# The first attention's probabilities transposed by the DMA engines

## The chip, the cores and the metric

One Trainium2 chip, all 8 cores. Each core runs the same program on its own share: 4 of the 32 sequences (256 query rows), with the context of all sequences as keys and values of the first attention. The cores do not exchange anything. The time is the device time of the slowest core, in microseconds; a profile shows the slowest core of one execution.

## The reference, cut to what matters

Four blocks follow each other: attention, feed-forward, attention, feed-forward, each with a residual. The change lies in the first attention alone:

```python
def _L0_xattn_ref(x, cond, Wq, bq, Wkv, bkv, Wp, bp):
    q = (x @ Wq + bq).reshape(1, B * N, H, hd)            # B*N = 2048 rows, H = 16, hd = 16
    kv = (cond @ Wkv + bkv).reshape(1, -1, 2, H, hd)
    ...
    q = _fq_sym(q, axis=-1)                               # 8-bit steps per row
    k = _fq_sym(k, axis=-1)
    v = _fq_sym(v, axis=2)
    attn = jnp.einsum('bhqd,bhkd->bhqk', q, k)
    attn = jax.nn.softmax(attn.astype(jnp.float32), axis=-1)
    attn = _fq_unsigned(attn, axis=-1)                    # round(p / (max / 255)), 0 to 255
    out = jnp.einsum('bhqk,bhkd->bhqd', attn, v)
    ...
    return out @ Wp + bp
```

All 2048 query rows attend to all 2048 context rows, in every head. The quantised probabilities are whole numbers from 0 to 255, so a byte holds each.

## The kernel before

The program is written out by hand for each engine (PE, DVE, ACT, POOL, and SP, which only issues DMAs). It is a row of blocks with a barrier of all engines between them: `l0_keys_values`, `l0_attention`, `l0_project_ffn`, `l1_attention_ffn`. Inside a block each engine runs its own list in program order, and semaphores order the engines among each other.

`l0_attention` makes N0 = 32 steps, n = 0 to 31: 16 heads by 2 tiles of 128 query rows. One step handles 128 query rows by 2048 keys:

- PE multiplies queries by keys (`score`, line 943), in two halves c of 1024 columns. The halves go round SLOTS = 3 PSUM buffers `ps_s`.
- DVE multiplies each half by the negative query step and finds the least (`scale`, line 997) into `neg_scores` (NEGS = 3 buffers); `row_bias` (line 1002) makes the bias of a step from its two minima. It stands behind the first half of the next step.
- ACT takes the exponential and writes bytes (`exp`, line 1026) into `probs`, 128 x 2048 uint8 (BUFS = 4).
- The weighing needs the keys on the partitions. So the bytes are transposed in pairs, as 1024 two-byte words: PE makes eight 128 x 128 transposes into the one PSUM buffer `ps_w` (`turn`, line 953), and `move_words` copies them into `words` (WORD_BUFS = 3): every third step by DVE (line 917), the others by ACT (line 919). The last step has no copy into `words`.
- POOL spreads the bytes of `words` to bf16 in `probsT` (line 1065, BUFS = 4); for the last step DVE and ACT do half each (lines 1017, 1039).
- PE weighs the values with them in 16 matmuls (`weigh`, line 967), five steps behind the scores, and the transposes stand three steps behind.

Beside this the stage prepares the second attention (`L1Prepare`): SP issues 13 weight loads in one go at its start (`load`, lines 755 to 766); `compress` on PE behind step 3; a mask on POOL ahead of step 20 (lines 776 to 780); and in three steps POOL converts a weight (line 1057). POOL issues two more weight loads, and DVE sums groups of them (line 635) behind the last scores. At the end stand `spread` on PE, `group_scales` and `rotate_keys` on DVE and `move` on ACT. `share` (line 1194) is DVE's first instruction in the next block.

## Time and profile before

| | |
|---|---|
| time, median of 3 runs | 288.01 us (287.12 to 290.27) |
| the profiled execution | 288.48 us, span of its slowest core 286.7 us |
| spans of the 8 cores | 281.4 to 286.7 us |
| busy over the span | PE 208.7 us (73%), DVE 244.3 (85%), ACT 168.6 (59%), POOL 164.3 (57%) |
| 72.4 to 172.4 us, about the attention | PE 72.5 us, DVE 94.4, ACT 89.6, POOL 72.3; granted clock 0.88 |

Times in the profile are microseconds from the span's start, on the slowest core, core 3. "Granted clock" is the share of TensorE's full 2.4 GHz: 1.00 is 2.4 GHz and 0.50 is 1.2 GHz. A busy PE is not PE at its peak, since matmuls are pipelined and their ends modelled; where the pace of PE matters, starts are taken from starts.

### The profile page before, as it was taken

What the parts mean: (1) busy time and instruction counts of PE and PEld (TensorE: products, weight loads), DVE (VectorE), ACT (ScalarE), POOL (GpSimd) and SP (SyncE); (2) the same over time, 40 slices, a digit from 0 to 9 for tenths busy, and PEclk for the clock granted to TensorE, in tenths of its full rate; (3) what the DMA queues carried; (4) which work ended last, traced back from release to release, by engine and by line L of the source; (5) the groups of instructions that cost most, each with busy time, mean ns of one, the idle gap of its engine ahead of it and who ended that gap; (6) DMA issues with size and microseconds to landing.
All of it is one profiled execution on the core that took longest, in us unless ns stands there. A gap on an engine that the chain in (4) does not pass through costs nothing. (4 is left out here: it accounts for less than half of the span.)

```text
span 286.7 us, 4967 instructions; the slowest of 8 cores (281.4 to 286.7 us)
## 1 busy us (share of the span) xinstructions
PE 208.7 (73%) x1903; PEld 139.7 (49%) x1903; DVE 244.3 (85%) x488; ACT 168.6 (59%) x196; POOL 164.3 (57%) x105
## 2 busy tenths in 40 slices
PE   0758977957487688576659698755327799899995
PEld 0645663547144445344335476311125589766474
DVE  0669999998898999999999989999998875956886
ACT  1023856786799899999998963433640343356310
POOL 6002773552426788799887669997692096581000
PEclk9999997987977987999997789965555999999999
DMA  4889600000499982000000003000000000000001
GB/s 92 132 178 360 206 3 0 0 2 0 51 135 208 250 257 83 0 2 0 2 0 3 2 1 112 0 0 0 0 3 0 0 2 0 5 0 0 3 0 37
DMA packets 9975, 15.29 MB, mean 53 GB/s; under 512 B 1472, under 2 KB 7424, under 8 KB 9728
## 3 DMA queue, kind: packets, MB, share of 16 engines
q1 hardware_dynamic: 7616, 13.41, 18.2%
q0 software_dynamic: 2336, 1.57, 4.4%
q8 instruction: 15, 0.25, 0.3%
q14 instruction: 8, 0.07, 0.1%
HBM read 16.29 MB, written 0.26 MB: 58 GB/s over the span
## 5 line engine op out<-in xcount | busy, mean ns | idle before, releaser
L997 DVE TENSOR_SCALAR_CACHE_REDUCE neg_scores<-ps_s,neg_q_step 128x1024 f32<-128x1024 f32 x64 | 80.4, 1279 | 4.3 <-PE ps_s L943 4.3
L1065 POOL TENSOR_SCALAR probsT<-words 128x2048 bf16<-128x2048 uint8 x31 | 58.6, 1897 | 23.7 <-ACT words L919 13.2
L1026 ACT ACTIVATE probs<-neg_scores,exp_bias 128x2048 uint8<-128x2048 f32 x32 | 63.8, 1996 | 3.2 <-DVE exp_bias L1002 2.9
L943 PE MATMUL ps_s<-kT,qT 128*128 128x512 bf16 x128 | 42.9, 424 | 4.0 <-DVE neg_scores L997 2.4
L953 PE MATMUL ps_w<-ident,probs 128*128 128x128 bf16 x244 | 22.1, 243 | 20.5 <-DVE words L917 14.3
L953 PEld LDWEIGHTS ps_w<-ident,probs 128*128 128x128 bf16 x244 | 17.5, 109 | 34.1 <-issue 31.7
L334 PE MATMUL ps_k<-w_qkv,condT 128*128 128x256 f32 x64 | 17.4, 432 | 11.9 <-DMA condT<-in_condT 10.7
L967 PEld LDWEIGHTS ps_o<-v_int,probsT 128*128 128x128 bf16 x512 | 17.7, 99 | 11.9 <-POOL probsT L1065 2.8
L502 POOL TENSOR_TENSOR rest<-kf,parts 128x1024 f32<-128x1024 f32 x4 | 8.5, 2129 | 26.2 <-ACT parts L428 26.2
L919 ACT ACTIVATE words<-ps_w 128x1024 uint16<-128x1024 uint16 x20 | 20.4, 1018 | 4.1 <-PE ps_w L953 4.1
L334 PEld LDWEIGHTS ps_k<-w_qkv,condT 128*128 128x128 f32 x64 | 13.7, 219 | 15.2 <-issue 10.8
L967 PE MATMUL ps_o<-v_int,probsT 128*128 128x16 bf16 x512 | 18.0, 171 | 3.0 <-POOL probsT L1065 1.5
L653 POOL TENSOR_TENSOR g_hat<-g_w,g_inv 128x1024 bf16<-128x1024 bf16 x6 | 11.5, 1910 | 14.3 <-POOLq L1141 11.9
L381 PE MATMUL ps_t<-ident,parts 128*128 128x128 bf16 x128 | 10.6, 254 | 7.4 <-DVEq L570 3.2
L361 PE MATMUL ps_v<-condT,w_qkv 128*128 128x512 f32 x32 | 15.7, 637 | 0.0
L669 POOL TENSOR_TENSOR g_hat<-g_hat,g_w 128x1024 bf16<-128x1024 bf16 x6 | 15.2, 2534 | 0.5
L504 POOL TENSOR_TENSOR parts<-rest,parts 128x1024 bf16<-128x1024 f32 x4 | 9.7, 2422 | 7.9 <-ACT parts L432 7.9
L381 PEld LDWEIGHTS ps_t<-ident,parts 128*128 128x128 bf16 x128 | 9.6, 115 | 8.9 <-issue 4.7
L668 POOL TENSOR_TENSOR g_hat<-g_hat,g_scale 128x1024 bf16<-128x1024 bf16 x6 | 11.5, 1922 | 4.0 <-ACT g_hat L660 3.9
L670 POOL TENSOR_TENSOR g_w<-g_w,g_hat 128x1024 bf16<-128x1024 bf16 x6 | 13.4, 2228 | 0.5
L943 PEld LDWEIGHTS ps_s<-kT,qT 128*128 128x128 bf16 x128 | 9.7, 103 | 6.9 <-DVE neg_scores L997 4.4
L145 DVE BATCH_NORM_STATS2 stats_ln<-x 128x6 f32<-128x256 f32 x8 | 3.3, 425 | 9.6 <-DMA x<-in_x 9.4
(274 smaller groups left out, 507.9 us busy)
## 6 DMA issues: line engine op xcount, KB each, us to landing
condT<-in_condT SPq DMA_DIRECT2D x4, 512.0 KB, 13.1
w_o<-in_W_oH SPq DMA_DIRECT2D x1, 2048.0 KB, 21.0
w<-in_L_ffn_w1T SPq DMA_DIRECT2D x1, 1024.0 KB, 12.6
w<-in_L_ffn_w2T SPq DMA_DIRECT2D x1, 1024.0 KB, 13.4
w<-in_L_ffn_w3T SPq DMA_DIRECT2D x1, 1024.0 KB, 16.7
g_w<-in_L_ffn_w_gate_up POOLq DMA_DIRECT2D x1, 1024.0 KB, 18.5
uqT<-in_W_uqT SPq DMA_DIRECT2D x1, 768.0 KB, 12.9
wqr<-in_W_qr_twice SPq DMA_DIRECT2D x1, 768.0 KB, 18.9
```

Of the source, the lines that this page charges most:

```text
L334: last = pe.matmul(ps_k[:, i, :], condT[:, b, tok], w[:, b, D:2 * D], start=(b == 0), stop=(b == KB - 1))
L361: last = pe.matmul(ps_v[n % 2][:], w[:, b, 2 * D + c * P:2 * D + (c + 1) * P], condT[:, b, j * 512:(j + 1) * 512], start=(b == 0), stop=(b ...
L381: last = pe.transpose(ps_t[i % TURNED][:, a, :], rows[:, a, :], k.ident16[:])
L669: link(pool.tensor_tensor(hat, hat, w, ALU.subtract))
L670: pool.tensor_tensor(w, w, hat, ALU.add).then_inc(k.g_made, 1)
L919: eng.activation(to, source, ACT.Copy).then_inc(words_by_act, 1)
L943: last = pe.matmul(ps_s[m % SLOTS][:, j * 512:(j + 1) * 512], k.qT[:, t, h % 2, h // 2, :], k.kT[:, h // 2, cols], start=True, stop=True)
L953: last = pe.transpose(to, rows[:, b * P:(b + 1) * P], k.ident16[:])
L967: last = pe.matmul(k.ps_o[:, n * HD0:(n + 1) * HD0], probsT[:, n % BUFS, b, r, :], k.v_int[:, b, r, h * HD0:(h + 1) * HD0], start=(b + r = ...
L997: vec.tensor_scalar(neg[:, n % NEGS, c * HALF:(c + 1) * HALF], ps_s[m % SLOTS][:], k.neg_q_step[:, t, h:h + 1], None, ALU.mult, ALU.min, a ...
L1026: act.activation(probs[:, n % BUFS, :], neg[:, n % NEGS, :], ACT.Exp, bias=bias[:, n % BUFS:n % BUFS + 1], scale=-1.0, accum_out=k.expsum[ ...
L1065: pool.tensor_scalar(probsT[:, n % BUFS], flat(words[:, n % WORD_BUFS]).bitcast(U8).rearrange("p (b n r) -> p b r n", r=2, n=P), 1.0, 0.0, ...
```

## The change

The probabilities are no longer transposed on PE. SP issues one DMA transpose per step, from `probs` (seen as 1024 two-byte words) straight into `words`, once the exponential is done and POOL has spread step n-3. `turn`, `ps_w`, `move_words` and its copies on ACT and DVE are gone. The exponential now waits for the words of step n-4, POOL's spread for the words of its own step. There is one semaphore per `words` buffer. `weigh` stands six steps behind the scores in place of five (`WEIGH_LAG`). The last step's spread by DVE and ACT now reads `words`; on DVE it stands behind `group_scales` and `rotate_keys`, and on ACT behind `move`.

The weight loads of `L1Prepare` go from SP to ACT: two behind the logarithm at the start (`load_keys`), then one behind each of the first twelve exponentials; `w_o` in two halves. The matmuls that keep PE warm at the end (`keep_warm`) are ten in place of five.

```diff
-    def load(self, sp):
+    def load_keys(self, eng):
         k = self.k
-        sp.dma_start(self.cond[:], k.ins["condT"].rearrange("(b p) n -> p b n", p=P)[:, :, 0:OWN]).then_inc(self.kvc_loaded, DMA)
-        sp.dma_start(self.w_kvc[:], k.ins["W_kvc_twice"].rearrange("(b p) n -> p b n", p=P)).then_inc(self.kvc_loaded, DMA)
...
-        for dst, name in ((k.uqT, "W_uqT"), (k.ukT, "W_ukT"), (k.wqr, "W_qr_twice")):
-            sp.dma_start(dst[:], k.ins[name]).then_inc(k.qk_loaded, DMA)
-        for dst, name in ((k.uvT, "W_uvT"), (k.w_o, "W_oH")):
-            sp.dma_start(dst[:], k.ins[name]).then_inc(k.vo_loaded, DMA)
+        eng.dma_start(self.cond[:], k.ins["condT"].rearrange("(b p) n -> p b n", p=P)[:, :, 0:OWN]).then_inc(self.kvc_loaded, DMA)
+        eng.dma_start(self.w_kvc[:], k.ins["W_kvc_twice"].rearrange("(b p) n -> p b n", p=P)).then_inc(self.kvc_loaded, DMA)
+    def load(self, eng, i):
+        k = self.k
+        dst, src, sem = (
+            (self.key[:], k.ins["key_index"].partition_broadcast(P), self.ids_loaded),
+            (self.seg[:], k.ins["seg"], self.ids_loaded),
...
+            (k.uqT[:], k.ins["W_uqT"], k.qk_loaded),
+            (k.uvT[:], k.ins["W_uvT"], k.vo_loaded),
+            (k.w_o[:, 0:H1 // 2], k.ins["W_oH"][:, 0:H1 // 2], k.vo_loaded),
+            (k.w_o[:, H1 // 2:], k.ins["W_oH"][:, H1 // 2:], k.vo_loaded))[i]
+        eng.dma_start(dst, src).then_inc(sem, DMA)
...
-BY_VEC = 3
+WEIGH_LAG = 6
...
-    def move_words(eng, n):
-        eng.wait_ge(turned, n + 1)
-        need(eng, probsT_ready, n - WORD_BUFS + 1)
-        source, to = flat(words_bank(n)).bitcast(U16), flat(words[:, n % WORD_BUFS])
-        if by_vec(n):
-            eng.tensor_copy(to, source).then_inc(words_by_vec, 1)
-        else:
-            eng.activation(to, source, ACT.Copy).then_inc(words_by_act, 1)
-    def wait_last(eng):
-        eng.wait_ge(turned, N0)
-        need(eng, weighted, N0 - BUFS)
...
+    def words_landed(eng, n):
+        eng.wait_ge(words_ready[n % WORD_BUFS], (n // WORD_BUFS + 1) * DMA)
+    LAST = N0 - 1
     def last_spread(j):
-        rows = probsT[:, (N0 - 1) % BUFS, j * TURNS // 2:(j + 1) * TURNS // 2]
-        return rows, flat(last_words[j]).bitcast(U8).rearrange("p (b n r) -> p b r n", r=2, n=P)
+        blocks = slice(j * TURNS // 2, (j + 1) * TURNS // 2)
+        return probsT[:, LAST % BUFS, blocks], flat(words[:, LAST % WORD_BUFS, blocks]).bitcast(U8).rearrange("p (b n r) -> p b r n", r=2, n=P)
...
-            def turn(n):
-                pe.wait_ge(exp_done, n + 1)
-                words_moved(pe, n - 1 if n < N0 - 2 else N0 - 3)
-                rows = probs[:, n % BUFS, :].bitcast(BF16)
-                for b in range(TURNS):
-                    to = words_bank(n)[:, b, :] if n < N0 - 1 else last_words[b // (TURNS // 2)][:, b % (TURNS // 2), :]
-                    last = pe.transpose(to, rows[:, b * P:(b + 1) * P], k.ident16[:])
-                last.then_inc(turned, 1)
...
-            for n in range(N0 + 5):
-                if n == N0:
-                    pe.wait_ge(scaled, 2 * N0)
+            for n in range(N0 + WEIGH_LAG):
                 if n < N0:
                     score(n, 0)
-                if 3 <= n < N0 + 3:
-                    turn(n - 3)
-                if n < N0:
                     score(n, 1)
-                if n >= 5:
-                    weigh(n - 5)
+                if n >= WEIGH_LAG:
+                    weigh(n - WEIGH_LAG)
                 if n == 3:
                     prepare.compress(pe)
-                if N0 <= n < N0 + 3:
-                    keep_warm(pe, ps_s[1][:, 512:1024], k.ident16[:], k.kT[:, 0, 0:512], (2, 1, 2)[n - N0])
+                if N0 <= n < N0 + WEIGH_LAG - 1:
+                    if n == N0:
+                        pe.wait_ge(scaled, 2 * N0)
+                    keep_warm(pe, ps_s[1][:, 512:1024], k.ident16[:], k.kT[:, 0, 0:512], 2)
                 if n == N0 + 2:
                     prepare.spread(pe)
...
-                if n >= 4 and by_vec(n - 4):
-                    move_words(vec, n - 4)
                 if n < N0:
                     scale(n, 0)
                 if 1 <= n <= N0:
                     row_bias(n - 1)
                 if n < N0:
                     scale(n, 1)
-            wait_last(vec)
-            vec.tensor_copy(*last_spread(0)).then_inc(last_probsT, 1)
             group_scales(k, vec, 0, 2)
             prepare.rotate_keys(vec)
+            words_landed(vec, LAST)
+            vec.wait_ge(weighted, N0 - BUFS)
+            vec.tensor_copy(*last_spread(0)).then_inc(last_probsT, 1)
         @block.scalar
         def _(act):
             def exp(n):
                 act.wait_ge(bias_ready, n + 1)
-                need(act, turned, n - BUFS + 1)
+                if n >= BUFS:
+                    words_landed(act, n - BUFS)
                 act.activation(probs[:, n % BUFS, :], neg[:, n % NEGS, :], ACT.Exp, bias=bias[:, n % BUFS:n % BUFS + 1], scale=-1.0,
                                accum_out=k.expsum[:, n:n + 1]).then_inc(exp_done, 1)
             act.activation(log_ratio[:], k.ratio[:], ACT.Ln).then_inc(log_ready, 1)
-            for n in range(N0 + 2):
-                if n >= 2 and not by_vec(n - 2):
-                    move_words(act, n - 2)
-                if n < N0:
-                    exp(n)
+            prepare.load_keys(act)
+            for n in range(N0):
+                exp(n)
+                if n < LOADS:
+                    prepare.load(act, n)
                 if n == 3:
                     prepare.move_compressed(act)
-            wait_last(act)
+            prepare.move(act)
+            words_landed(act, LAST)
+            act.wait_ge(weighted, N0 - BUFS)
             act.activation(*last_spread(1), ACT.Copy).then_inc(last_probsT, 1)
-            prepare.move(act)
         @block.sync
         def _(sp):
-            prepare.load(sp)
+            for n in range(N0):
+                sp.wait_ge(exp_done, n + 1)
+                need(sp, probsT_ready, n - WORD_BUFS + 1)
+                sp.dma_start_transpose(words[:, n % WORD_BUFS], probs[:, n % BUFS, :].bitcast(U16)).then_inc(words_ready[n % WORD_BUFS], DMA)
...
-                words_moved(pool, n)
+                words_landed(pool, n)
                 need(pool, weighted, n - BUFS + 1)
                 pool.tensor_scalar(probsT[:, n % BUFS], flat(words[:, n % WORD_BUFS]).bitcast(U8).rearrange("p (b n r) -> p b r n", r=2, n=P),
                                    1.0, 0.0, ALU.mult, ALU.add).then_inc(probsT_ready, 1)
```

What stands in a row on PE in the middle of the attention, first before. `ps_s` are scores, `ps_w` transposed words, `ps_o` the weighed values; the waits are for `exp_done` and the free `ps_w` (`words_by_vec`), for DVE's passes (`scaled`) and for POOL's spread (`probsT_ready`):

```order
L953 MATMUL ps_w<-ident,probs 128x128 [waits at_words_by_vec,at_exp_done]
L953 MATMUL ps_w<-ident,probs 128x128 x7
L943 MATMUL ps_s<-kT,qT 128x512 [waits at_scaled]
L943 MATMUL ps_s<-kT,qT 128x512
L967 MATMUL ps_o<-v_int,probsT 128x16 [waits at_probsT_ready]
L967 MATMUL ps_o<-v_int,probsT 128x16 x15
```

Two score matmuls, which stand ahead of these rows, complete a step. Now, at the same place, a whole step:

```order
L925 MATMUL ps_s<-kT,qT 128x512 [waits at_scaled]
L925 MATMUL ps_s<-kT,qT 128x512
L925 MATMUL ps_s<-kT,qT 128x512 [waits at_scaled]
L925 MATMUL ps_s<-kT,qT 128x512
L940 MATMUL ps_o<-v_int,probsT 128x16 [waits at_probsT_ready]
L940 MATMUL ps_o<-v_int,probsT 128x16 x15
```

The eight transposes between the halves and their waits for ACT and the copies are gone.

On ACT in the first third of the attention, before:

```order
L1026 ACTIVATE probs,expsum<-neg_scores,exp_bias 128x2048 [waits at_turned,at_bias_ready]
L919 ACTIVATE words<-ps_w 128x1024 [waits at_probsT_ready,at_turned]
L1026 ACTIVATE probs,expsum<-neg_scores,exp_bias 128x2048 [waits at_turned,at_bias_ready]
L919 ACTIVATE words<-ps_w 128x1024 [waits at_probsT_ready,at_turned]
L1026 ACTIVATE probs,expsum<-neg_scores,exp_bias 128x2048 [waits at_turned,at_bias_ready] x2
```

And now, at the steps with the large loads:

```order
L995 ACTIVATE probs,expsum<-neg_scores,exp_bias 128x2048 [waits at_words2_ready,at_bias_ready]
L776 DMA uqT<-in_W_uqT 128x1536
L995 ACTIVATE probs,expsum<-neg_scores,exp_bias 128x2048 [waits at_words0_ready,at_bias_ready]
L776 DMA ukT<-in_W_ukT 128x1024
L995 ACTIVATE probs,expsum<-neg_scores,exp_bias 128x2048 [waits at_words1_ready,at_bias_ready]
L776 DMA wqr<-in_W_qr_twice 96x2048
L995 ACTIVATE probs,expsum<-neg_scores,exp_bias 128x2048 [waits at_words2_ready,at_bias_ready]
L776 DMA uvT<-in_W_uvT 128x1024
```

A load has come between every two exponentials where a copy was between some, and the exponential waits for a `words` buffer in place of PE's transposes.

## Rows read from the trace of the kernel before

**Rows 1.** Page, costliest groups: line, engine, tiles, xcount | busy, mean ns

```profile
L997 DVE TENSOR_SCALAR_CACHE_REDUCE neg_scores<-ps_s,neg_q_step 128x1024 f32<-128x1024 f32 x64 | 80.4, 1279 | 4.3 <-PE ps_s L943 4.3
L1065 POOL TENSOR_SCALAR probsT<-words 128x2048 bf16<-128x2048 uint8 x31 | 58.6, 1897 | 23.7 <-ACT words L919 13.2
L1026 ACT ACTIVATE probs<-neg_scores,exp_bias 128x2048 uint8<-128x2048 f32 x32 | 63.8, 1996 | 3.2 <-DVE exp_bias L1002 2.9
```

**Rows 2.** Instructions of L917: duration ns min/median/max, first, last start

```profile
L917 DVE COPY words<-ps_w x10: 680/686/693, 89.1 to 165.5; 128x1024 uint16<-128x1024 uint16 x10
```

**Rows 3.** Timeline of DVE: start us, us, engine line op tiles xcount [idle]

```profile
74.03 1.28 DVE L997 TENSOR_SCALAR_CACHE_REDUCE neg_scores<-ps_s,neg_q_step 128x1024 f32<-128x1024 f32 x1 [1.29 <-PE ps_s L943]
...
77.77 1.28 DVE L997 TENSOR_SCALAR_CACHE_REDUCE neg_scores<-ps_s,neg_q_step 128x1024 f32<-128x1024 f32 x1
...
87.89 1.28 DVE L997 TENSOR_SCALAR_CACHE_REDUCE neg_scores<-ps_s,neg_q_step 128x1024 f32<-128x1024 f32 x1
...
132.52 0.69 DVE L917 COPY words<-ps_w 128x1024 uint16<-128x1024 uint16 x1
133.12 1.27 DVE L997 TENSOR_SCALAR_CACHE_REDUCE neg_scores<-ps_s,neg_q_step 128x1024 f32<-128x1024 f32 x1
...
162.95 1.28 DVE L997 TENSOR_SCALAR_CACHE_REDUCE neg_scores<-ps_s,neg_q_step 128x1024 f32<-128x1024 f32 x1
```

**Rows 4.** Timeline of PE

```profile
109.64 1.02 PE L943 MATMUL ps_s<-kT,qT 128*128 128x512 bf16 x2
110.44 1.06 PE L953 MATMUL ps_w<-ident,probs 128*128 128x128 bf16 x8
111.30 1.06 PE L943 MATMUL ps_s<-kT,qT 128*128 128x512 bf16 x2
...
165.13 0.62 PE L967 MATMUL ps_o<-v_int,probsT 128*128 128x16 bf16 x16
165.60 1.01 PE L868 MATMUL ps_s<-kT,ident 128*128 128x512 bf16 x2
```

**Rows 5.** Windows: from:to length, PE busy (x), clock, DMA share, GB/s

```profile
110.00:112.00 2.00, 2.00 (x12) 0.50 0.18 74
...
164.00:166.00 2.00, 1.70 (x26) 0.50 0.03 8
```

**Rows 6.** Timelines of ACT and DVE at the attention's end

```profile
165.65 1.99 ACT L1026 ACTIVATE probs<-neg_scores,exp_bias 128x2048 uint8<-128x2048 f32 x1
...
168.59 1.22 DVE L1017 CAST probsT<-ps_w 128x1024 bf16<-128x1024 uint8 x1 [0.39 <-PE ps_s L953]
...
172.42 0.35 DVE L1194 RECIPROCAL share<-expsum 128x32 f32<-128x32 f32 x1 [0.54 <-PEq L934]
```

**Rows 7.** DMA issues: out<-in engine op xcount, KB each, median us to landing

```profile
cond_own<-in_condT SPq DMA_DIRECT2D x1, 256.0 KB, 5.9
...
out<-x SPq DMA_DIRECT2D x2, 128.0 KB, 1.7
...
w_kvc<-in_W_kvc_twice SPq DMA_DIRECT2D x1, 128.0 KB, 7.7
```

**Rows 8.** Timeline of the queue of SP

```profile
73.35 0.37 SPq L755 DMA_DIRECT2D cond_own<-in_condT  x1
...
79.45 2.75 SPq L762 DMA_DIRECT2D w_dq<-in_L_xattn_W_dq  x1
...
89.24 2.04 SPq L766 DMA_DIRECT2D uvT<-in_W_uvT  x1
```

**Rows 9.** Timeline of POOL around the mask

```profile
139.84 0.19 POOL L776 CAST segf<-seg 128x4 f32<-128x4 int32 x1
...
143.97 5.62 POOL L1065 TENSOR_SCALAR probsT<-words 128x2048 bf16<-128x2048 uint8 x3
```

**Rows 10.** Window while loading: PE PEld DVE ACT POOL busy, clock, DMA share, GB/s

```profile
89.00:94.00 5.00, 4.99 (x65) 3.33 (x66) 3.99 (x9) 4.72 (x4) 3.44 (x2) 0.66 1.06 241
```

**Rows 11.** Timeline of ACT at the stage's start

```profile
74.65 0.20 ACT L1030 ACTIVATE w_log_ratio<-w_ratio 128x3 f32<-128x3 f32 x1
```

More of the change, by code:

```diff
@@ L718, in l1_begin @@
         "l1", "dq_loaded biased qk_loaded qk_made qk_moved vo_loaded vo_made vo_moved")
+LOADS = 12
 class L1Prepare:
@@ L842, in fold_values @@
     if a == 0:
-        pe.wait_ge(k.vo_loaded, 2 * DMA)
+        pe.wait_ge(k.vo_loaded, 3 * DMA)
     need(pe, k.vo_moved, a - 1)
@@ L888, in l0_attention @@
     ps_s = [k.ps(f"ps_s{j}", [P, HALF]) for j in range(SLOTS)]
-    ps_w = k.ps("ps_w", [P, TURNS, P], BF16)
-    (scored, scaled, bias_ready, exp_done, turned, words_by_act, words_by_vec, probsT_ready, weighted, last_probsT, log_ready) = k.sems(
-        "at", "scored scaled bias_ready exp_done turned words_by_act words_by_vec probsT_ready weighted last_probsT log_ready")
-    def by_vec(n):
-        return n % BY_VEC == BY_VEC - 1 or n >= N0 - 3
-    prepare = L1Prepare(k, [ps_s[m // 2][:, m % 2 * 512:(m % 2 + 1) * 512] for m in range(2 * SLOTS)])
@@ L898, in words_bank @@
-    def words_bank(n):
-        return ps_s[SLOTS - 1][:, 512:1024].bitcast(BF16).rearrange("p (b n) -> p b n", n=P) if n == N0 - 2 else ps_w[:]
-    def words_moved(eng, n):
-        if n >= 0:
-            vec_count = sum(by_vec(m) for m in range(n + 1))
-            if by_vec(n):
-                eng.wait_ge(words_by_vec, vec_count)
-            else:
-                eng.wait_ge(words_by_act, n + 1 - vec_count)
-    def move_words(eng, n):
-        eng.wait_ge(turned, n + 1)
-        need(eng, probsT_ready, n - WORD_BUFS + 1)
-        source, to = flat(words_bank(n)).bitcast(U16), flat(words[:, n % WORD_BUFS])
-        if by_vec(n):
-            eng.tensor_copy(to, source).then_inc(words_by_vec, 1)
-        else:
-            eng.activation(to, source, ACT.Copy).then_inc(words_by_act, 1)
@@ L921, in wait_last @@
-    def wait_last(eng):
-        eng.wait_ge(turned, N0)
-        need(eng, weighted, N0 - BUFS)
-    last_words = [ps_w[:, 0:TURNS // 2], ps_s[0][:, 0:TURNS // 2 * P // 2].bitcast(BF16).rearrange("p (b n) -> p b n", n=P)]
+    (scored, scaled, bias_ready, exp_done, probsT_ready, weighted, last_probsT, log_ready, *words_ready) = k.sems(
+        "at", "scored scaled bias_ready exp_done probsT_ready weighted last_probsT log_ready " +
+              " ".join(f"words{j}_ready" for j in range(WORD_BUFS)))
```

12 lines of the change are left out of this document (6 added, 6 removed).

## The prediction

> **What bounds the kernel now.** I read the page's costliest groups first, then the order in time on DVE through the first attention, then PE, the end of that stage, and the DMA rows. The attention runs from DVE's first score pass at 74.03 us to the barrier behind which `share` is made at 172.42 us [rows 3, 6]: a third of the span. It makes 32 steps (16 heads, two query tiles). In each, DVE passes over 2 x 1024 scores (64 passes of 1.28 us), ACT takes the exponential (2.00 us), POOL spreads the transposed bytes to bf16 (1.90 us) [rows 1]. Where DVE neither copies nor waits, eight passes take from 77.77 to 87.89 us [rows 3]: 10.12 / 4 = **2.53 us a step**, with the row bias in it. ACT and POOL need less, so DVE sets the pace. The 32 steps last from 74.03 to 162.95 + 1.28 = 164.23 us, 90.2 us [rows 3], against a floor of 32 x 2.53 = 81.0. The 9.2 between are: nine word copies by DVE inside the loop (of the ten from `ps_w`, the last, at 165.5 us, comes behind it), each of which pushes the next pass back by 133.12 - 132.52 = 0.60 us [rows 2, 3], 5.4 in all; 4.3 us of idle before line 997 [rows 1], of which 1.3 precede the first pass [rows 3], so 3.0; and 0.8 of small gaps.
>
> The idle comes from PE at the lower of its two levels. From 110 to 112 us the granted clock is 0.50, that is 1.2 GHz, and PE is busy throughout [rows 5]. There two score matmuls take 0.80 us (109.64 to 110.44), eight transposes 0.86, and 16 weighing matmuls 0.47 (165.13 to 165.60, again at 0.50) [rows 4, 5]. A step of PE is then 2 x 0.80 + 0.86 + 0.47 = 2.93 us, more than DVE's 2.53.
>
> **The change part by part.** *The copies on DVE and ACT go.* DVE gets back 5.4 us inside the loop. ACT loses its own, but was not the pace.
>
> *The transposes on PE go.* At 1.2 GHz a step is 2.93 - 0.86 = 2.07 us, below 2.53, so PE holds back DVE no longer even if it had that level throughout. I credit 3.3 of the 3.8 us of idle and gaps. The bounds: nothing back, or all of it.
>
> *A DMA transpose of 128 x 1024 two-byte words (256 KB) per step on SP's queue.* No row shows one. Two times matter. First the landing time L, from issue to words. The nearest rows are plain transfers: 128 KB stored from a quiet core in 1.7 us; `cond_own`, also 256 KB, in 5.9 us behind others; `w_kvc`, 128 KB, in 7.7 [rows 7]. I bound L by 1.7 and 7.7. Quiet for most of the stage, and twice the size of the store, it should be near 2 x 1.7 = 3.4; I take 3.5, and 5.9 while weights load. Three loops hold L:
> - Three `words` buffers: the transpose of step n waits for the spread of n-3, so the pace is kept while L + 1.90 <= 3 x 2.53, **L <= 5.7**.
> - Four `probs` buffers: the exponential of n waits for the words of n-4, so L <= 4 x 2.53 - 2.00 = 8.1.
> - PE weighs step n-6 ahead of the scores of n+1. As DVE begins step n's first pass, the exponential of n-1 still needs about 3.4 us (the rest of the pass, the bias, 2.00), so that of n-6 was done 5 x 2.53 - 3.4 = 9.2 us ago, and L + 1.90 <= 9.2. The mask work holds POOL from 139.84 to 143.97 [rows 9], 4.1 us, of which step n's own 0.63 of slack takes little; L = 3.5 + 1.9 + 3.5 = 8.9 still fits.
>
> So at 3.5 every loop holds, and at 5.9 the first is over by 0.2 / 3 = 0.07 us a step for some 14 steps, 1.0 us at most. Second, how long the issue occupies SP: a plain issue takes 0.37 us on a free queue, 2.75 on a crowded one [rows 8]. Nothing else stands on SP's queue in this stage, so up to 2.53 it costs nothing; the upper end would be a pace of 2.75.
>
> *The loads move from SP to ACT.* Fourteen issues, two ahead of the exponentials and one behind each of the first twelve. ACT has 2.53 - 2.00 = 0.53 us free a step, and 0.37 fits. What is queued behind an issue is the next exponential, for which DVE waits once three `neg_scores` buffers are full. They land later and in part beside the transposes: from 89 to 94 us the DMA engines are taken whole (share 1.06) at 241 GB/s [rows 10]. With the excess of L above I charge 1.5 us for loading; the bounds are 0 and 7.5 (below).
>
> *The first two loads start later.* They went out at 73.35 us [rows 8]; now ACT issues them behind its logarithm, which ends at 74.85 [rows 11]. So `w_kvc`, with its 7.7 us, lands about 1.4 us later, and `compress` holds the scores on PE behind it: 1.0 us, since DVE has a pass in hand; bounds 0 and 2.
>
> *The end.* Before, from the last pass (164.23) to `share` (172.42) is 8.2 us, in it ACT's last exponential, which starts only at 165.65 because a copy delays it [rows 6]. After, it ends at about S + 2.4 with S the last pass's end; then L, the last spread (1.22 on DVE [rows 6]), weighing with its start 0.65, barrier 0.5: S + 4.8 + L. At L = 3.5 this is 8.3, a loss of 0.1 us; in general L - 3.4. `group_scales` and `rotate_keys` now lie inside that wait. PE's warming matmuls too, so it may enter the next stage at the lower clock; I charge nothing, at most 1.
>
> Sum: -5.4 - 3.3 + 1.5 + 1.0 + 0.1 = **-6.1 us**. The profiled execution took 288.5 us (span 286.7), so 282.4; it was 0.5 above the median of the runs, 288.0. **I predict 282 us.** Behind the barrier nothing changes and all engines start together, so the gain should arrive whole.
>
> **The rivals.** *A, the forecast:* transposes below 5.7 us, DVE at its floor: 279 to 285.
> *B, the issues on ACT eat the gain:* if crowded issues cost ACT what uvT cost SP, 2.04 us [rows 8], each of the six large loads delays it by 2.00 + 2.04 - 2.53 = 1.5 us, 9.1 in all, less about 1.6 that the buffers hold: 7.5 in place of my 1.5, or 288.4, no change. For it: the DMA engines are full while they go out. Against: they are spaced by a step, where SP sent them back to back. An issue on SP of 2.75 us gives nearly the same: 32 x 0.22 = 7.0 more, 289.
> *C, the transpose's landing time becomes the pace:* the `words` loop then runs at (L + 1.90) / 3, with the decision at L = 5.7. The stage takes 32 (L + 1.90) / 3 and the end L - 3.4 more. It equals the 90.2 of before at L = 6.3, and 7.7 gives 102.4 + 4.3 = 106.7, 16.5 more: 305 us. For it: 5.9 us for a plain 256 KB is already there, and no row shows a transposed one. Against: that row was crowded, and the 128 KB store took 1.7.
> The Trainium skill ("VectorE: DVE Perf Modes", the three transpose paths) gives 1309 ns for a 128 x 128 bf16 transpose by DMA against 390 on TensorE; eight one after another would be L = 10.5 and, as an estimate, 337 us. The Trainium skill's "Advanced Engine Details and Errata" (X-Bar Transpose, TRN2) says instead that such transfers are as fast as regular ones, which is case A; no row of before decides between the two.
>
> **How the numbers follow.** A 0.57, B 0.17, C 0.26: most rows put L well under the limit, but the one of the same size lies on it. About 1%, 2.9 us, is what a measurement of this kernel can tell from no change: below 285.1 is faster (A), to 290.9 the same (B), above it slower (C). For 8 in 10 the range runs from 279, the floor with all idle back, to 300, which leaves out the slow half of C and the last of A. A's own range is 279 to 285.
>
> **What would show it.** Line 966's passes should follow at 2.53 us a step with hardly any idle put down to PE; the transposes should land in 3 to 4 us when nothing loads, with SP waiting for `exp_done`, not for `probsT_ready`; POOL should be idle only for words; ACT's exponentials between the loads should stay under 2.53 us apart. SP waiting for POOL, or ACT for words, with steps over 2.6 us, would show C; gaps on ACT behind the load issues, B. A last spread that waits more than 4 us after the last exponential would move the end. I am wrong if a transpose takes more than 5.7 us or a step is bound by anything but DVE.

## The result and the profile after

The changed kernel takes 310.73 us (median of 4 runs, 306.82 to 311.36); the kernel before took 288.54 beside it (4 runs). The ratio is 1.073, with an interval of 1.067 to 1.080: it is slower. The profiled execution has a span of 309.2 us on its slowest core, 22.5 more than the 286.7 of before. Some executions show one half of the cores at a lower clock and take longer; the times and ratios given are of the others, and of the one-queue kernel below, profiled in such an execution, core 7 of the other half is read.

The page's costliest groups answer to [rows 1]; `L966` is what `L997` was, `L1039` what `L1065` was, `L995` what `L1026` was:

```profile
L966 DVE TENSOR_SCALAR_CACHE_REDUCE neg_scores<-ps_s,neg_q_step 128x1024 f32<-128x1024 f32 x64 | 79.9, 1279 | 31.8 <-PE ps_s L925 31.8
L995 ACT ACTIVATE probs<-neg_scores,exp_bias 128x2048 uint8<-128x2048 f32 x32 | 64.1, 2002 | 45.7 <-DMA words<-probs 32.0
L1039 POOL TENSOR_SCALAR probsT<-words 128x2048 bf16<-128x2048 uint8 x31 | 58.2, 1899 | 46.9 <-DMA words<-probs 46.9
```

The busy times have hardly moved, but DVE now stands idle for 31.8 us ahead of its passes, where it was 4.3. This is the slowest core, core 4; over the eight cores that idle runs from 16.0 to 31.8 us, before from 2.2 to 4.3. PE is named as its releaser, but behind PE stands POOL, which waits 46.9 us for the transposed words and for nothing else named there, and ACT waits 32.0 us for the same. All three engines of the loop wait for DMA transposes.

The instructions of line 1018, the transposes, for the whole kernel and then for stretches of time (x, duration of the issue on SP's queue in ns min/median/max, first and last start; the last line of each gives issue to landing):

```profile
L1018 SPq DMA_TRANSPOSE words<-probs x32: 1231/1236/9768, 78.0 to 187.0; - x32
...
DMA to landing us min/median/max: 3.0/3.6/28.0
...
L1018 SPq DMA_TRANSPOSE words<-probs x2: 4284/6424/8565, 106.1 to 110.5; - x2
...
DMA to landing us min/median/max: 20.2/24.1/28.0
...
L1018 SPq DMA_TRANSPOSE words<-probs x1: 9768/9768/9768, 128.4 to 128.4; - x1
...
DMA to landing us min/median/max: 11.8/11.8/11.8
...
L1018 SPq DMA_TRANSPOSE words<-probs x20: 1231/1232/1811, 140.5 to 187.0; - x20
...
DMA to landing us min/median/max: 3.0/3.0/5.2
```

There are three stretches. From 140.5 us on a transpose lands in 3.0 us (the median of 20) and occupies SP for 1.23, both better than I had assumed. The five from 103.9 to 128.4 us land in 12 to 28 us, and the issue alone holds SP for up to 9.8. The seven ahead of them, at first beside the `g_w` loads of POOL, land in 4.2 to 13.0 us. On the other cores the slowest landing is 15.0 to 19.7 us.

ACT's timeline shows the stalls and what stands beside them. An `ACTq` row is a load that ACT issues:

```profile
75.85 2.00 ACT L995 ACTIVATE probs<-neg_scores,exp_bias 128x2048 uint8<-128x2048 f32 x1 [2.15 <-DVE exp_bias L971]
75.86 0.35 ACTq L776 DMA_DIRECT2D key_index<-in_key_index  x1
...
106.42 2.00 ACT L995 ACTIVATE probs<-neg_scores,exp_bias 128x2048 uint8<-128x2048 f32 x1 [0.36 <-DVE exp_bias L971]
106.42 0.33 ACTq L776 DMA_DIRECT2D w_o<-in_W_oH  x1
...
118.76 2.00 ACT L995 ACTIVATE probs<-neg_scores,exp_bias 128x2048 uint8<-128x2048 f32 x1 [10.25 <-DMA words<-probs]
118.80 0.33 ACTq L776 DMA_DIRECT2D w_o<-in_W_oH  x1
...
126.42 2.00 ACT L995 ACTIVATE probs<-neg_scores,exp_bias 128x2048 uint8<-128x2048 f32 x1 [5.57 <-DMA words<-probs]
...
138.52 2.00 ACT L995 ACTIVATE probs<-neg_scores,exp_bias 128x2048 uint8<-128x2048 f32 x1 [10.00 <-DMA words<-probs]
...
143.42 2.00 ACT L995 ACTIVATE probs<-neg_scores,exp_bias 128x2048 uint8<-128x2048 f32 x1 [0.82 <-DVE exp_bias L971]
...
145.95 2.00 ACT L995 ACTIVATE probs<-neg_scores,exp_bias 128x2048 uint8<-128x2048 f32 x1 [0.43 <-DVE exp_bias L971]
```

Each half of `w_o` goes out with an exponential, and behind it the next ones wait 10.25, 5.57 and 10.00 us for words. Since the loads are tied to ACT's steps, a stall also spreads them: the second half of `w_o` waited 12.4 us behind the first and so met the transposes once more. Once the loads have landed, the exponentials follow at the floor: 145.95 - 143.42 = 2.53 us. DVE stops a little later and goes on a little later; its first stop, ahead of 94.57 us, belongs to the opening stretch:

```profile
94.57 1.28 DVE L966 TENSOR_SCALAR_CACHE_REDUCE neg_scores<-ps_s,neg_q_step 128x1024 f32<-128x1024 f32 x1 [4.89 <-PE ps_s L925]
...
122.20 1.28 DVE L966 TENSOR_SCALAR_CACHE_REDUCE neg_scores<-ps_s,neg_q_step 128x1024 f32<-128x1024 f32 x1 [9.56 <-PE ps_s L925]
...
129.87 1.28 DVE L966 TENSOR_SCALAR_CACHE_REDUCE neg_scores<-ps_s,neg_q_step 128x1024 f32<-128x1024 f32 x1 [5.04 <-PE ps_s L925]
...
141.97 1.28 DVE L966 TENSOR_SCALAR_CACHE_REDUCE neg_scores<-ps_s,neg_q_step 128x1024 f32<-128x1024 f32 x1 [9.48 <-PE ps_s L925]
```

The windows of the kernel after (busy time of PE, PEld, DVE, ACT, POOL, then clock, DMA share, GB/s):

```profile
110.00:115.00 5.00, 0.23 (x1) 0.00 (x0) 2.64 (x7) 0.00 (x0) 0.00 (x0) 0.50 1.53 90
...
125.00:130.00 5.00, 1.63 (x19) 0.86 (x20) 0.13 (x1) 2.10 (x2) 1.90 (x1) 0.50 1.84 89
...
155.00:165.00 10.00, 6.84 (x79) 3.09 (x80) 10.00 (x21) 8.27 (x9) 9.83 (x8) 0.83 0.57 108
```

In the stalls the DMA engines are counted as more than full (1.53, 1.84) while they move only 90 GB/s; the plain loads of before moved 241 GB/s at 1.06 [rows 10]. In the quiet stretch one transpose in 2.53 us takes 0.57 of the 16 engines, about 1.4 us each. A share that can pass 1 is a rough measure of load, and so is every sum below that is made of it.

The 22.5 us add up. The passes last from 72.0 to 183.9, 111.9 us (before 90.2): that is the floor of 81.0 plus 31.8 - 1.3 = 30.5 of idle and 0.4 of small gaps. Of the 30.5, 4.9 are the stop ahead of 94.57 us; 25.5 come later. From the last pass to `share` it is 11.0 us (before 8.2). The first pass begins 2.0 us earlier than before; in the runs below it lies anywhere from 71.3 to 75.2, so I don't put that down to the change. Behind `share` both take 114.3. So 21.7 + 2.8 - 2.0 = 22.5.

### The profile page after: what moved, and what is told of

Its sections match the earlier page's. It is cut to its first block and busy times, and to the rows that moved or that the text cites. A ratio compares the mean times of both kernels' runs of the same rounds, so it can differ in the third digit from the quotient of the medians.

```text
span 309.2 us, 4420 instructions; the slowest of 8 cores (292.8 to 309.2 us)
## 1 busy us (share of the span) xinstructions
PE 199.5 (65%) x1636; PEld 122.6 (40%) x1652; DVE 237.7 (77%) x477; ACT 151.6 (49%) x176; POOL 164.1 (53%) x105
## 2 busy tenths in 40 slices
DMA packets 43910, 23.66 MB, mean 77 GB/s; under 512 B 35280, under 2 KB 41232, under 8 KB 43536
## 5 line engine op out<-in xcount | busy, mean ns | idle before, releaser
L966 DVE TENSOR_SCALAR_CACHE_REDUCE neg_scores<-ps_s,neg_q_step 128x1024 f32<-128x1024 f32 x64 | 79.9, 1279 | 31.8 <-PE ps_s L925 31.8
L995 ACT ACTIVATE probs<-neg_scores,exp_bias 128x2048 uint8<-128x2048 f32 x32 | 64.1, 2002 | 45.7 <-DMA words<-probs 32.0
L1039 POOL TENSOR_SCALAR probsT<-words 128x2048 bf16<-128x2048 uint8 x31 | 58.2, 1899 | 46.9 <-DMA words<-probs 46.9
L925 PE MATMUL ps_s<-kT,qT 128*128 128x512 bf16 x118 | 45.0, 495 | 13.0 <-DVE neg_scores L966 10.2
L940 PE MATMUL ps_o<-v_int,probsT 128*128 128x16 bf16 x512 | 18.7, 174 | 42.5 <-POOL probsT L1039 42.2
L925 PEld LDWEIGHTS ps_s<-kT,qT 128*128 128x128 bf16 x128 | 10.5, 110 | 31.5 <-DVE neg_scores L966 23.7
L334 PE MATMUL ps_k<-w_qkv,condT 128*128 128x256 f32 x64 | 16.5, 416 | 10.1 <-DMA condT<-in_condT 9.5
L334 PEld LDWEIGHTS ps_k<-w_qkv,condT 128*128 128x128 f32 x64 | 13.2, 210 | 12.9 <-issue 10.9
L361 PE MATMUL ps_v<-condT,w_qkv 128*128 128x512 f32 x32 | 14.5, 597 | 1.4 <-ACT vT L438 1.4
L670 POOL TENSOR_TENSOR g_w<-g_w,g_hat 128x1024 bf16<-128x1024 bf16 x6 | 13.4, 2230 | 0.5
L381 PE MATMUL ps_t<-ident,parts 128*128 128x128 bf16 x128 | 8.2, 219 | 7.5 <-DVE kT L560 2.8
L381 PEld LDWEIGHTS ps_t<-ident,parts 128*128 128x128 bf16 x128 | 7.4, 98 | 8.9 <-issue 5.1
L1672 PE MATMUL ps_aq<-wguT,h_parts 128*128 128x512 bf16 x34 | 9.3, 379 | 0.1
L361 PEld LDWEIGHTS ps_v<-condT,w_qkv 128*128 128x128 f32 x32 | 5.9, 190 | 7.4 <-issue 5.7
L550 DVE TENSOR_TENSOR kf<-k,kstep 128x1024 f32<-128x1024 int8 x4 | 8.6, 2147 | 0.1
```

The lines of the kernel that those rows point to most:

```text
L334: last = pe.matmul(ps_k[:, i, :], condT[:, b, tok], w[:, b, D:2 * D], start=(b == 0), stop=(b == KB - 1))
L361: last = pe.matmul(ps_v[n % 2][:], w[:, b, 2 * D + c * P:2 * D + (c + 1) * P], condT[:, b, j * 512:(j + 1) * 512], start=(b == 0), stop=(b ...
L381: last = pe.transpose(ps_t[i % TURNED][:, a, :], rows[:, a, :], k.ident16[:])
L670: pool.tensor_tensor(w, w, hat, ALU.add).then_inc(k.g_made, 1)
L925: last = pe.matmul(ps_s[m % SLOTS][:, j * 512:(j + 1) * 512], k.qT[:, t, h % 2, h // 2, :], k.kT[:, h // 2, cols], start=True, stop=True)
L940: last = pe.matmul(k.ps_o[:, n * HD0:(n + 1) * HD0], probsT[:, n % BUFS, b, r, :], k.v_int[:, b, r, h * HD0:(h + 1) * HD0], start=(b + r = ...
```

## The experiments

The first theory was that the transposes lose against the weight loads on the same 16 DMA engines. The rivals: the transposes are slow in themselves; the issues on ACT cost the time; the loads' order and queue matter and not their bytes.

**All large loads late.** Everything from `q_tab` on, and both `g_w` loads of POOL, go out only when the last words have landed.

```diff
-                if n < LOADS:
+                if n < 4:
                     prepare.load(act, n)
...
             words_landed(act, LAST)
+            for i in range(4, LOADS):
+                prepare.load(act, i)
...
-            load_groups(k, pool)
...
+            words_landed(pool, LAST)
+            load_groups(k, pool)
```

> The changed kernel, with the eight loads behind q_tab (q_tab, w_dq, uqT, ukT, wqr, uvT, w_o twice) and both loads of g_w issued only when the last words have landed. Nothing is left out; the next stage waits for the weights, so the time of interest is that from DVE's first to its last score pass. Theory A (ordinary transfers in flight stretch the DMA transposes): all transposes but perhaps the first three land in 3.0 to 3.6 us, the 64 passes take 82 to 84 us (floor 81.0, 111.9 in the changed kernel on its slowest core), and DVE's idle before them falls from 31.8 us to under 4. Theory B (the transposes are slow by themselves in the first two thirds, by their three buffers or by their issue): the passes still take over 100 us. The whole: 6 MB late at some 250 GB/s are 24 us, of which the next stage hides a part, so 285 to 305 us.

The page's group of the passes, line 1020 (the transposes) and a window of this kernel:

```profile
L966 DVE TENSOR_SCALAR_CACHE_REDUCE neg_scores<-ps_s,neg_q_step 128x1024 f32<-128x1024 f32 x64 | 79.0, 1268 | 1.3 <-PE ps_s L925 1.3
```

```profile
L1020 SPq DMA_TRANSPOSE words<-probs x32: 1217/1217/1429, 81.2 to 159.1; - x32
...
DMA to landing us min/median/max: 3.0/3.1/5.6
```

```profile
100.00:150.00 50.00, 36.71 (x390) 15.85 (x388) 50.00 (x101) 41.30 (x41) 46.71 (x29) 0.83 0.70 106
```

All 32 steps run at the floor, from 75.2 to 156.1, 81.0 us, and DVE idles only ahead of its first pass. It is one execution, but all eight cores agree: 80.9 to 81.0 us of passes, 1.0 to 1.4 of idle. With nothing beside them the transposes never hold up the loop, even though PE's mean clock there is 0.83. The whole kernel is no better for it: 316.9 us, outside what I had expected for the total, since the loads now stand in front of the next stage (the `g_w` loads land in about 30 us, and POOL waits 35 us for them). One transpose occupies 0.70 x 2.53 = 1.8 us of all engines here, 1.4 in the kernel after.

**Only one group late.** The same edit for ACT's loads alone, and for POOL's two `g_w` loads alone.

> Only the eight large loads issued by ACT are late; g_w is loaded by POOL at the stage's start as in the changed kernel. Theory A1 (any transfer stretches them, each stall belongs to the transfers beside it): the stall from 80 to 91 us stays (about 8 us of DVE's idle), those from 108 to 140 go; the passes take 88 to 92 us. Theory A2 (only the loads on ACT's queue, the other hardware queue, do it): no stall at all, 82 to 84 us. Theory A3 (only POOL's software queue does it, and what follows is its aftermath): over 100 us.

> Only the two loads of g_w by POOL are late; ACT issues its loads as in the changed kernel. Theory A1: the first stall goes, the passes take 100 to 105 us with landings of 10 us and more beside uvT and w_o. Theory A2 (only ACT's queue): the same or more. Theory A3 (only POOL's software queue): 82 to 84 us, all landings at 3.0 to 3.6.

The passes' group, ACT's loads late first, then that of `g_w` late:

```profile
L966 DVE TENSOR_SCALAR_CACHE_REDUCE neg_scores<-ps_s,neg_q_step 128x1024 f32<-128x1024 f32 x64 | 79.4, 1276 | 9.7 <-PE ps_s L925 9.7
```

```profile
L966 DVE TENSOR_SCALAR_CACHE_REDUCE neg_scores<-ps_s,neg_q_step 128x1024 f32<-128x1024 f32 x64 | 79.9, 1278 | 27.4 <-PE ps_s L925 27.4
```

Without ACT's loads the passes last 89.4 us and idle 9.7 (over the cores 85.4 to 90.7 and 5.7 to 11.0), with the slowest landing (16.5 us) while `g_w` comes in. Without `g_w` they last 107.6 and idle 27.4 on the slowest core (95.6 to 109.2 and 15.5 to 29.0 over the cores; the expected 100 to 105 lies in the middle of that). On the slowest cores the parts follow the bytes in flight, 4.7 MB from ACT against 1.5 MB of `g_w`; that bytes are not all that counts is shown further down. The totals, 297.0 and 321.6 us, hold the price of the late loads too.

**The loads on ACT without DMA transposes.** The kernel before, with its transposes on PE, but `load_keys` and `load` on ACT as in the change.

```diff
             act.activation(log_ratio[:], k.ratio[:], ACT.Ln).then_inc(log_ready, 1)
+            prepare.load_keys(act)
...
+                if n < LOADS:
+                    prepare.load(act, n)
...
-            prepare.load(sp)
```

> The kernel before, with the weight loads moved from SP to ACT exactly as the change does it, transposes still on PE. My theory: the issue takes 0.33 to 0.52 us and runs beside the exponential, so nothing changes: within 1% of before, DVE's idle before its passes near the 4.3 us of before. Rival (moving the loads costs a part of the 22 us, by delaying the exponentials or the keys for compress): 291 us or more.

289.0 us (six runs), ratio 1.003 (0.998 to 1.009): no change that can be measured. Fourteen issues on ACT cost nothing here, as the rows 75.85 and 75.86 above suggest: the issue takes 0.35 us on ACT's queue while its own exponential runs.

**Order and size of the loads.** First ACT's loads on SP's queue, all but the first two behind a transpose; then ACT's large loads cut into 34 pieces, issued over steps 4 to 29.

```diff
+            prepare.load_keys(sp)
...
                 sp.dma_start_transpose(words[:, n % WORD_BUFS], probs[:, n % BUFS, :].bitcast(U16)).then_inc(words_ready[n % WORD_BUFS], DMA)
+                if n < LOADS:
+                    prepare.load(sp, n)
```

```diff
-                if n < LOADS:
+                if n < 4:
                     prepare.load(act, n)
+                elif n < 30:
+                    for i in range((n - 4) * len(pieces) // 26, (n - 3) * len(pieces) // 26):
+                        act.dma_start(pieces[i][0], pieces[i][1]).then_inc(pieces[i][2], DMA)
```

> The changed kernel with the weight loads issued by SP, each behind the transpose of its step, so that loads and transposes share one hardware queue; g_w still comes by POOL at the start. Theory E (engine time: what counts is how long the 16 DMA engines are taken by both together): DVE's idle before its passes stays above 20 us (31.8 in the changed kernel). Theory Q (two hardware queues that take turns are what stretches a transpose): in one queue a transpose waits for at most the load ahead of it, some 4 us for 1 MB at 250 GB/s, so only the first stall beside g_w is left, 8 to 12 us of idle, and landings under 10 us beside w_o.

> The changed kernel with the large loads cut into 34 pieces of 128 to 192 KB (w_o by head, the others by four heads) that ACT issues over 26 exponentials, one or two behind each; g_w as in the changed kernel. In e1 a transpose alone takes the DMA engines for about 0.55 of each step, 1.4 us; a piece is about 0.8 us at 250 GB/s, so both fit into 2.53. Theory E (engine time): the stalls from 108 to 140 us go, DVE's idle falls to the 8 to 12 us beside g_w, as with the late loads of e2 (9.7). If a transpose is stretched by any load beside it far beyond its engine time, idle stays above 20 us and landings above 6 us all along.

Line 1016 of the one-queue kernel on core 7, then line 1032 of the kernel with pieces on its slowest core:

```profile
L1016 SPq DMA_TRANSPOSE words<-probs x32: 1216/1222/5690, 77.7 to 168.7; - x32
...
DMA to landing us min/median/max: 3.0/4.1/13.4
```

```profile
L1032 SPq DMA_TRANSPOSE words<-probs x32: 1231/1234/10093, 79.1 to 172.7; - x32
...
DMA to landing us min/median/max: 3.0/4.7/16.4
```

297.3 and 296.4 us (one run each), with 94.0 and 93.4 us of passes and 13.8 and 13.5 of idle on these cores (one queue 10.9 to 13.8 of idle over cores 4 to 7, pieces 7.6 to 13.5 over all). Both are better than the change by some 14 us and still slower than before. How the loads go out thus matters for more than half of the idle (30.5 in the change); some 12 us stay, once the 1.3 ahead of the first pass is taken off.

A good part of what stays is the stop beside `g_w`, which neither edit touches. The first row is of the one-queue kernel, the second of the one with pieces:

```profile
94.65 1.28 DVE L966 TENSOR_SCALAR_CACHE_REDUCE neg_scores<-ps_s,neg_q_step 128x1024 f32<-128x1024 f32 x1 [5.29 <-PE ps_s L925]
...
99.04 1.28 DVE L976 TENSOR_SCALAR_CACHE_REDUCE neg_scores<-ps_s,neg_q_step 128x1024 f32<-128x1024 f32 x1 [8.26 <-PE ps_s L935]
```

The slowest landings, 13.4 and 16.4 us, are those of the very first transposes, too. Behind this stop the one queue idles 7.2 us, with landings up to 9.5, and the pieces 3.8 us, with landings up to 8.0, where the change idles 25.5 for the same bytes. So for one queue theory Q had the landings right and the idle nearly, and theory E, over 20 us, is out; for the pieces, 12.1 us in all against the expected 8 to 12, engine time fits.

Why something stays behind `g_w` as well, the load of the engines suggests. These are windows of the kernel before, whose transfers in this stage are loads alone:

```profile
75.00:85.00 10.00, 7.61 (x36) 3.46 (x36) 10.00 (x20) 7.83 (x7) 3.68 (x6) 0.83 0.93 121
85.00:95.00 10.00, 6.85 (x85) 4.20 (x84) 8.99 (x20) 9.69 (x13) 6.74 (x5) 0.83 1.09 206
95.00:105.00 10.00, 7.54 (x93) 5.00 (x94) 9.31 (x19) 9.03 (x10) 6.93 (x5) 0.83 1.04 250
105.00:115.00 10.00, 7.90 (x104) 4.86 (x102) 9.71 (x22) 9.22 (x10) 8.74 (x5) 0.83 0.32 128
```

They keep all engines for 10 x (0.93 + 1.09 + 1.04 + 0.32) = 33.8 us. Thirty-two transposes at 1.4 to 1.8 us are 45 to 58 more. Together that is 79 to 92 us of work for the DMA engines in a stage whose floor is 81.0, so hardly any room is left over. This is an estimate; that it is the reason for the part that stays was not tried by itself.

**Transposes by DMA only once the loads are in.** The kernel before for the first 14 steps, with its loads on SP at the start; DMA transposes for the last 18, `WEIGH_LAG` 6, and the spread of the keys directly behind the last scores.

```diff
+SPREAD_AT = 0
+BY_DMA = 14
+WEIGH_LAG = 6
...
-                if 3 <= n < N0 + 3:
+                if 3 <= n < BY_DMA + 3:
                     turn(n - 3)
...
             prepare.load(sp)
+            for n in range(BY_DMA, N0):
+                sp.wait_ge(exp_done, n + 1)
+                need(sp, probsT_ready, n - WORD_BUFS + 1)
+                sp.dma_start_transpose(words[:, n % WORD_BUFS], probs[:, n % BUFS, :].bitcast(U16)).then_inc(words_ready[n % WORD_BUFS], DMA)
```

> The kernel before for the first 14 steps (PE transposes, copies by ACT and DVE, loads on SP and POOL at the start, which land by about 107 us), DMA transposes of SP for the other 18, weighing six steps behind, and spread on PE right behind the last scores. Theory A (only transfers beside them hurt the transposes): all 18 land in 3.0 to 3.6 us; the passes lose the copies of steps 14 to 26 (five, 3.0 us) and the idle of PE's low clock there, so they take 86 to 87 us in place of 90.2; with a tail like before, 284 to 286 us, a ratio of 0.985 to 0.995. If the DMA transposes hurt in another way that the loads only hid, it is not under 288.

285.24 us against 288.64, ratio 0.988 (0.982 to 0.995): faster than before, by less than 2%. The passes last 84.8 us (before 90.2, expected 86 to 87), and all 18 transposes land in 3.0 to 4.9 us.

Then the same with the change over at step 11 (`BY_DMA = 11`), about the first that the loads allow by the trace:

> As e6, but the DMA transposes begin with step 11 in place of 14, so the first one is issued at about 111 us, where the loads of e6 have just ended (its DMA share falls from 0.99 to 0.41 between 100 and 110 us). Theory A (it pays up to the end of the loads, and costs from there on): one copy less by DVE (0.6 us), landings 3.0 to 3.6 with perhaps one or two above 5; the time is that of e6 or up to 1 us less, 284 to 285.5. If landings above 8 us appear, the loads of the slower cores end later and it is slower than e6.

Line 1048 of this kernel, whose first transpose goes out at 108.6 us as the loads end:

```profile
L1048 SPq DMA_TRANSPOSE words<-probs x21: 1231/1233/2769, 108.6 to 159.7; - x21
...
DMA to landing us min/median/max: 3.0/3.1/4.7
```

283.66 us, a little under the expected 284, ratio 0.984 (0.980 to 0.988), with 83.4 us of passes. The last transposes land about as quickly as the first (4.2 and 4.3 us at most), so it doesn't matter how far the stage has got.

Was the gain perhaps only from the spread's new place? The kernel before with that edit alone:

```diff
-                if n == N0 + 2:
+                if n == N0:
                     prepare.spread(pe)
```

> The kernel before with spread on PE right behind the last scores in place of two steps later, and no DMA transposes: the part of e6 that has nothing to do with transposes. If the gain of e6 (1.2%) comes from the DMA transposes, this one stays within 0.4% of before (287.5 to 289.5). If it is the end of the stage that gained, this one is near 285.

290.32 us, ratio 1.007 (1.005 to 1.010): a little slower, outside what I had expected. From the last pass to `share` its cores take 9.2 to 11.3 us, where those of before take 8.1 to 10.5. So the gain above is not the spread's. It lies in the passes, where the transposes are; that weighing six steps behind in place of five has no part in it was not tried by itself.

**One load put back beside them.** The 14-step kernel, with `w_o` (2 MB) taken from SP's start and issued by ACT behind the exponential of step 21.

```diff
-        for dst, name in ((k.uvT, "W_uvT"), (k.w_o, "W_oH")):
-            sp.dma_start(dst[:], k.ins[name]).then_inc(k.vo_loaded, DMA)
+        sp.dma_start(k.uvT[:], k.ins["W_uvT"]).then_inc(k.vo_loaded, DMA)
...
+                if n == 21:
+                    act.dma_start(k.w_o[:], k.ins["W_oH"]).then_inc(k.vo_loaded, DMA)
```

> As e6, but w_o (2 MB) is not loaded at the stage's start by SP: ACT issues it behind the exponential of step 21, in the middle of a stretch in which e6's transposes all land in 3.0 to 3.6 us. It prices one plain load beside the transposes. Theory A: alone it would take about 8 us at 250 GB/s; the transposes of steps 21 to 24 land in 8 to 28 us in place of 3, DVE idles 8 to 20 us there, and the rest of the stage runs at 2.53 us a step again. Rival (the stalls of the changed kernel came from the start of the stage, from g_w or from several loads together): landings under 6 us and no idle.

Line 1049 in the stretch of this load (both groups hold the transpose of 137.4 us), then the pass that DVE makes late:

```profile
L1049 SPq DMA_TRANSPOSE words<-probs x2: 1232/3082/4932, 134.8 to 137.4; - x2
...
DMA to landing us min/median/max: 9.9/10.8/11.7
...
L1049 SPq DMA_TRANSPOSE words<-probs x2: 3702/4317/4932, 137.4 to 142.4; - x2
...
DMA to landing us min/median/max: 5.7/7.8/9.9
```

```profile
150.13 1.28 DVE L993 TENSOR_SCALAR_CACHE_REDUCE neg_scores<-ps_s,neg_q_step 128x1024 f32<-128x1024 f32 x1 [3.62 <-PE ps_s L941]
```

This is the cause by itself. The transposes ahead of the load land in 3.0 to 4.7 us, the three beside it in 11.7, 9.9 and 5.7, and DVE stops for 3.6 us; once `w_o` has landed, 11.1 us after its issue, they are back at 3.0. The kernel takes 289.05 us in its one run, against 285.24 without that load. The stall is smaller than expected (5.8 us of idle in all, 1.4 of them ahead of the first pass), and on three of the eight cores, whose slowest landing is 9.0 to 9.3 us, DVE loses only 0.5 to 1.3 us: the buffers take up a single late landing. So a load beside the transposes does stretch them, but one 2 MB load costs far less than its share of the 25.5 us that the change loses to 4.7 MB. Why the stalls there are so deep, with several loads in a row, stays open.

**The tail.** In the change PE has ten warming matmuls in place of five behind the last scores. The 14-step kernel without any:

```diff
-                if N0 <= n < N0 + WEIGH_LAG - 1:
-                    if n == N0:
-                        pe.wait_ge(scaled, 2 * N0)
-                    keep_warm(pe, ps_s[1][:, 512:1024], k.ident16[:], k.kT[:, 0, 0:512], 2)
+                if n == N0:
+                    pe.wait_ge(scaled, 2 * N0)
```

> As e6 without the ten matmuls that keep PE warm at the attention's end. In e6 they lie between the last five weighings, at 1.2 GHz, 0.8 us a pair, and the last weighing ends 2.6 us behind the last spread. My theory: they are on the path there, the stage ends 2 to 3 us earlier, and since the clock of the next stage's start was low in e6 anyway the whole gains 1 to 3 us: 282.5 to 284.5. Rival: without them the next stage's matmuls run longer at the lower clock and give it back: 285 or more.

283.46 us, ratio 0.981 (0.977 to 0.984), as expected. The last pass lies 8.0 us ahead of `share` in place of 9.8, and on all eight cores 8.0 to 8.3 in place of 9.1 to 10.1. The whole is not told apart as clearly, as the intervals of the two ratios touch.

Last, both gains together, the change over at step 11 and no warming:

> The kernel with transposes on TensorE for the first 11 steps and by DMA for the last 21, and without the ten warming matmuls at the stage's end. Theory: the two gains are independent, since one lies in the loop (copies of steps 11 to 13 gone: passes 83.4 us long in place of 84.8) and the other behind it (last pass to share 8.0 us in place of 9.8). Then the time is that of e8_hybrid11, 283.7, less 1.8: 281.9 us, within 281 to 283. Rival: without the warming matmuls the stage behind the barrier starts at the lower clock and what is gained ahead of it is lost there: 283.5 or more, with the part behind the barrier over 115.3 us long, 1 us more than the 114.3 of before.

283.07 us, ratio 0.981 (0.975 to 0.987). It is about 1.9% faster than before, but not told apart from the last two kernels, and 0.07 us outside the theory's window; the gains don't show as independent. The rival is not borne out either: behind `share` the profiled execution takes 281.1 - 166.15 = 114.95 us, under its 115.3. Its passes took 83.5 us and its tail 8.75, neither quite the best of the two; on all cores the tail is 8.6 to 9.0 us here.

## Why the prediction was wrong

The forecast of 282 us and its range up to 300 both missed 310.7. By its own steps:

- **The copies (-5.4) and PE's idle (-3.3).** Right, as far as the transposes have the DMA engines to themselves. With all loads late, 32 steps take 81.0 us, the floor with 9.2 gone. In the change itself the same 9.2 are gone, but under 30.5 us of new idle.
- **"I take 3.5, and 5.9 while weights load."** The step that failed. The quiet value was 3.0 and the issue 1.23 us, so far the loops held as worked out. Beside the loads it was 4.2 to 13.0 us at first and then 12 to 28. I had bounded L by 7.7 from rows in which one plain transfer stood behind others. But a transpose is made of small packets: the kernel after has 35,280 under 512 B, the one before 1,472. It takes 1.4 us of all engines even alone, and in a crowd the loads' packets presumably lie between its own; that the small packets are the reason was not tried. What the runs show is that a landing time read from a different kind of transfer was no upper bound.
- **The loading term (+1.5, bounds 0 to 7.5).** It measured 30.5 on the slowest core. It followed from L: the `words` loop, which I had let run over by 0.2 us, was over by up to 22. I also let [rows 10], a full DMA share of 1.06 without any transpose in it, pass as a reason for 0.07 us a step, where it says that hardly any room was left. And I took 14 steps for the load's length, though loads issued step by step last longer when the steps do.
- **The words loop and its limit of 5.7.** It fits as a limit for landings that follow each other: inside the loop nothing waits for words but POOL while all land in 3.0 to 4.9. A landing or two beyond it are partly taken up by the buffers, as the single load shows. Rival C's mechanism came true, at 26 in 100, only not as a constant L over 32 steps: its median was 3.0 over the last 20 of them, and for others it was far beyond the rival's 7.7.
- **B, the issues on ACT.** Refuted by its own run: 0.33 to 0.52 us each, while an exponential runs.
- **Compress later (+1.0).** Nothing. `w_kvc` landed in 2.8 us, not the 7.7 of [rows 7], presumably since the loads no longer follow it back to back, and DVE waited for nothing there (its first idle inside the loop begins at 89.7 us).
- **The tail (+0.1).** It measured +2.8: 11.0 us, and 10.2 to 11.3 over the cores (before 8.1 to 10.5). With L = 3.0 my formula gives 7.8. These are rows of the timeline of all engines at the end:

```profile
188.34 2.07 PE L804 MATMUL ps_s<-kvT,w_kr 64*128 64x256 f32 x4
...
190.35 1.12 PE L808 MATMUL ps_s<-ident,kvT 64*64 64x64 f32 x16
190.45 0.69 DVE L832 TENSOR_TENSOR cond_own<-ps_s,k_tabs 128x512 f32<-128x512 f32 x1 [1.21 <-PE ps_s L804]
...
191.51 0.77 ACT L825 ACTIVATE kv<-ps_s 64x256 f32<-64x256 f32 x2 [4.74 <-PE ps_s L808]
191.64 0.69 DVE L987 CAST probsT<-words 128x1024 bf16<-128x1024 uint8 x1
...
192.29 1.06 ACT L1010 ACTIVATE probsT<-words 128x1024 bf16<-128x1024 uint8 x1
...
193.93 0.62 PE L940 MATMUL ps_o<-v_int,probsT 128*128 128x16 bf16 x16
...
194.88 0.35 DVE L1168 RECIPROCAL share<-expsum 128x32 f32<-128x32 f32 x1 [2.55 <-PEq L916]
```

  The words of the last step are there at 190.0, but DVE casts its half at 191.64 and ACT the other at 192.29. DVE first rotates the keys, for which the first part of PE's spread (2.07 us from 188.34) has to end; ACT first moves what the second part makes, which ends at 191.47. That spread stands ahead of the last three weighings, with the warming matmuls between them, and the last weighing needs ACT's half. I had let `rotate_keys` lie in the wait without asking what it waits for, and didn't price ACT's `move` at all. In the 14-step kernel 1.8 us come back without the warming matmuls. Behind `share` its slowest core takes 114.95 us without them (282.4 - 167.45) and 114.25 with them (283.7 - 169.45), but this 0.7 can't be put down to them: in the kernel before, too, four cores take 114.2 or 114.3 us there and four 114.9 or 115.0.

Of the two pages that I weighed, the first was no guide to L. The Trainium skill's "VectorE: DVE Perf Modes" (the three transpose paths) has 1309 ns for one 128 x 128 block; eight blocks in one instruction landed in 3.0 us here, not 10.5. The Trainium skill's "Advanced Engine Details and Errata" (X-Bar Transpose, TRN2) calls such transfers as fast as regular ones, at an expected 350 to 400 GB/s: alone the landing agrees (3.0 us, against 2.8 for the plain 256 KB of `cond_own` in the kernel after), but the engines moved 108 GB/s at a share of 0.57, which would be 189 if full, by this estimate, where plain loads moved 241 at 1.06. By the measurement a transpose takes more of the engines than a plain load of its bytes; equal latencies hid that.

## What to carry to other kernels

Before work is moved to the DMA engines, add up what it takes of them in the same stage and not only how long one transfer lasts: a full DMA share in a window of the kernel before was here the place where the new transfer on the critical loop waited, whichever queue issued the loads. How the loads go out is worth a try of its own: the same bytes in one queue with the transposes, or in pieces, cost 7.2 and 3.8 us in place of 25.5. A transpose by DMA paid where nothing was loading, 1 to 2% in this kernel, so the way of transposing can change in the middle of a loop, at the step at which the last load lands. When a step is placed inside a wait, look at what it waits for itself.
